# One multiply and one sum for three state pairs, and the fourth pair's sum last, in a selective-scan token loop

**Profile.** How to read it: one execution, slowest core, us unless ns; L and a number is a source line. 1 busy time by engine, 2 the same in 40 slices (tenths; PEclk the granted TensorE clock), 3 DMA queues, 4 the chain that set the end, 5 groups by cost and what they waited for, 6 DMA issues and landing times.

```text
span 2249.6 us, 42377 instructions
## 1 busy us (share of the span) xinstructions
PE 1936.6 (86%) x15732; PEld 1171.9 (52%) x15732; DVE 1391.2 (62%) x4000; ACT 888.0 (39%) x1526; POOL 397.7 (18%) x459
## 2 busy tenths in 40 slices
PE   4899987888877778899998637999999999889997
PEld 3577665555554555567776422333333333247776
DVE  5646346776567455522333737999999999933332
ACT  2444333443432444344432553444444444233332
POOL 1400000000000000000001332344444444410000
PEclk8899997888988787899999865555555555579999
DMA  5000021222202223200000453222222121300000
GB/s 182 1 1 0 0 61 37 60 51 40 86 0 61 48 55 61 51 1 0 0 0 19 136 121 49 52 45 47 49 45 53 41 55 40 107 4 5 5 5 5
DMA packets 181415, 94.43 MB, mean 42 GB/s; under 512 B 97824, under 2 KB 175056, under 8 KB 180432
## 3 DMA queue, kind: packets, MB, share of 16 engines
q1 hardware_dynamic: 180456, 92.13, 17.0%
q10 hardware_dynamic: 816, 0.39, 0.1%
HBM read 68.62 MB, written 23.49 MB: 41 GB/s over the span
## 4 chain that ended last, share of the span: by engine, by line
PE 41%; issue 25%; DVE 21%; DMA 5%; ACT 3%; SPq 2%; POOL 2%; DVEq 0%; POOLq 0%; ACTq 0%
PE bank L873 11%; PE bank L856 9%; DVE arena L1602 6%; DVE arena L1595 5%; PE bank L1294 3%; DVE arena L538 3%; PE bank L1264 2%; PE bank L1280 2%; DMA arena<-k_scr 2%; DMA arena<-arena 2%; PE bank L505 2%; ACT arena L1399 2%; PE bank L620 1%; SPq L777 1%; PE bank L1214 1%
## 5 line engine op out<-in xcount | busy, mean ns | idle before, releaser
L873 PEld LDWEIGHTS bank<-arena 128*128 128x128 f32 x3520 | 426.5, 199 | 55.5 <-issue 38.0
L873 PE MATMUL bank<-arena 128*128 128x128 f32 x3520 | 433.0, 283 | 14.8 <-DVE y L1091 12.9
L856 PE MATMUL bank<-normed_t,arena 128*128 128x512 f32 x896 | 413.3, 610 | 5.5 <-DVE arena L1020 4.4
L1399 ACT ACTIVATE arena<-bank 128x512 f32<-128x512 f32 x512 | 264.9, 604 | 348.3 <-PE bank L1264 348.0
L1088 DVE SCALAR_TENSOR_TENSOR y<-bank,gates,y 128x128 f32<-128x128 f32 x480 | 135.1, 345 | 335.8 <-PE bank L873 333.3
L1602 DVE TENSOR_TENSOR arena<-bank,arena 128x256 f32<-128x256 f32 (+1 forms) x683 | 316.3, 515 | 0.6 <-PE bank L1280 0.6
L1595 DVE TENSOR_TENSOR arena<-arena 128x512 f32<-128x512 f32 (+1 forms) x512 | 274.2, 577 | 41.9 <-ACT arena L1399 32.1
L1294 PE MATMUL bank<-arena 128*32 128x256 f32 x1878 | 275.9, 633 | 0.6 <-DVE arena L1602 0.6
L957 ACT ACTIVATE arena<-bank,f_b 128x512 f32<-128x512 f32 x256 | 174.6, 689 | 246.3 <-PE bank L856 244.3
L856 PEld LDWEIGHTS bank<-normed_t,arena 128*128 128x128 f32 x896 | 168.5, 196 | 188.4 <-issue 177.8
L538 DVE TENSOR_REDUCE arena<-bank 128x2 f32<-128x512 f32 (+1 forms) x256 | 148.0, 620 | 130.5 <-PE bank L508 85.6
(11 more groups left out here) (286 smaller groups left out, 2299.6 us busy)
## 6 DMA issues: line engine op xcount, KB each, us to landing
arena<-q_scr SPq DMA_DIRECT2D x48, 192.0 KB
arena<-k_scr SPq DMA_DIRECT2D x48, 192.0 KB
arena<-dtp_scr SPq DMA_DIRECT2D x192, 48.0 KB
arena<-up_scr SPq DMA_DIRECT2D x128, 72.0 KB
arena<-bp_scr SPq DMA_DIRECT2D x128, 36.0 KB
arena<-in_f_up SPq DMA_DIRECT2D x2, 2048.0 KB
arena<-in_f_down SPq DMA_DIRECT2D x2, 2048.0 KB
q_scr<-arena SPq DMA_DIRECT2D x8, 384.0 KB, 2.5
```

Source lines behind the costliest of these rows:

```text
L856: pe.matmul(bank[:, u % 4, :], up[:, u * P:(u + 1) * P], normed_t[:, :], start=True, stop=True)\
L873: m = pe.matmul(bank[:, 4 + i % 2, t_ * D:(t_ + 1) * D], hidden(k, i, f, slice(t_ * P, (t_ + 1) * P)), down[:, (h0 + f) * D:(h0 + f + 1) * ...
L1399: act.activation(to, bank[:, dg, :].rearrange("p (d x u) -> p x d u", d=8, u=2), ACT.Exp).then_inc(ss["decay"], 1)
```

**Timings so far.**

- time, median of 3 runs: 2253.41 us (2245.42 to 2255.29)
- the profiled execution's own time: 2251.43 us
- its span: 2249.6 us
- VectorE busy: 1391.2 us (62%)
- TensorE (matmul) busy: 1936.6 us (86%)
- GpSimd busy: 397.7 us (18%)
- the loop's sums, L1602: 316.3 us busy for 683 of them, 0.6 us idle before
- the loop's multiplies, L1595: 274.2 us busy for 512 of them, 41.9 us idle before
- first and last multiply of the loop start at: 1352.4 and 1978.8 us

**Reference program.**

```python
def step(h, inp):
    xt, Bt, Ct, dtt, det = inp
    A_bar = jnp.exp(A[None] * dtt[:, :, None])
    h = A_bar * h + dtt[:, :, None] * Bt[:, None, :] * xt[:, :, None]
    yt = jnp.einsum('bdn,bn->bd', h, Ct)
    return (h, yt)
# 256 tokens, d_inner 256, d_state 64
y = ys + D * x_conv
y = (y * jax.nn.silu(z)) @ W_out
```

**Modification.** Pairs 0 to 2 are multiplied in one operation of 768 columns and summed in one; the fourth pair's sum moves from the first to the last of the sums. The semaphore "h" now counts pairs 0 to 2 once per step, and those that need all four pairs wait for "h3".

```diff
@@ TensorE
                     if s_ and pp == 0:
-                        pe.wait_ge(ss["h"], 2 * s_ - 1 + pg)
+                        pe.wait_ge(ss["h3" if pg else "h"], s_)
@@
             def read_out(s_):
-                pe.wait_ge(ss["h"], 2 * (s_ + 1))
+                pe.wait_ge(ss["h3"], s_ + 1)
@@ ScalarE
                     if c >= 2:
-                        act.wait_ge(ss["h"], 2 * CH * (c - 1))
+                        act.wait_ge(ss["h3"], CH * (c - 1))
@@ VectorE
-                for n, of in enumerate((slice(0, 2), slice(2, 3))):
-                    if s_:
-                        dve.wait_ge(ss["h"], 2 * s_ - 1 + n)
-                    dve.tensor_tensor(hstate[:, s_ % 2, of, :], hstate[:, (s_ + 1) % 2, of, :], decay[c % 2][:, of, tt // 2, :, tt % 2], ALU.mult)\
-                       .then_inc(ss["ah"], 1)
+                of = slice(0, 3)
+                if s_:
+                    dve.wait_ge(ss["h"], s_)
+                dve.tensor_tensor(hstate[:, s_ % 2, of, :], hstate[:, (s_ + 1) % 2, of, :], decay[c % 2][:, of, tt // 2, :, tt % 2], ALU.mult)\
+                   .then_inc(ss["ah"], 1)
                 dve.wait_ge(ss["b"], s_ + 1)
                 drives = bank[:, 4:6, :].rearrange("p k c -> p (k c)").rearrange("p (a d) -> p a d", d=DI)
-                for of, ready, done in ((3, "ah3", "h3"), (slice(0, 2), "ah", "h"), (slice(2, 3), "ah", "h")):
-                    dve.wait_ge(ss[ready], s_ + 1 if of == 3 else 2 * s_ + 1 + of.start // 2)
+                for of, ready, done in ((slice(0, 3), "ah", "h"), (3, "ah3", "h3")):
+                    dve.wait_ge(ss[ready], s_ + 1)
                     now = state(s_, of)
                     dve.tensor_tensor(now, drives[:, of, :], now, ALU.add).then_inc(ss[done], 1)
@@ the DMA queue, before the last feed-forward weights
-                    sp.wait_ge(ss["h"], 2 * CH * (NCH - 1))
+                    sp.wait_ge(ss["h3"], CH * (NCH - 1))
```

**Effect.** New time over old: 1.0103, so slower.

| | before | changed |
|---|---|---|
| time, median of 4 runs each | 2249.41 us (2237.69 to 2255.29) | 2270.65 us (2265.19 to 2274.23) |
| ratio, 95% interval | | 1.0103 (1.0075 to 1.0132) |
| span of the profiled execution | 2249.6 us | 2272.4 us |
| first to last multiply of the token loop | 625.8 us | 649.2 us |
| GpSimd busy | 397.7 us | 488.9 us |

The change makes the kernel slower by 1.0%, 21 us. The whole difference lies in the token loop: the last step's multiply (before: the first of its two) starts 649.2 us after the first, 23.4 us more than before, and the spans differ by 22.8 us.

A forecast was written before the change was run, and what follows sets the result against it. VectorE was taken as the limit. A loss of 0.5 us a step beside GpSimd, less 0.04 us saved, over 256 steps adds 118 us: 2372 us predicted, between 2315 and 2405.

The forecast's parts named there:

- GpSimd's multiply will lie under VectorE's next multiply: Token loop: GpSimd's multiply of pair 3 starts about 0.2 us into VectorE's multiply, nearly all of it under that, both reading SBUF.
- That meeting costs VectorE 0.5 us in every step: Token loop: VectorE's multiply loses 0.5 us a step to GpSimd's; less the 0.04 us saved, 118 us over 256 steps.
- Two operations fewer save 0.04 us a step, since the dependent one starts 0.04 us late: VectorE's step in the token loop: 2.18 us with the merges, 0.04 less than now, about 10 us over 256 steps.
- TensorE does not bind: Token loop: TensorE's drive products have the whole next multiply to finish in, so they set no limit; no size given.
- Strongest other side: the slow first step was a start-up effect, or the engines slip past each other, 2243 us: Token loop: no loss from the meeting, only 0.04 us a step saved, about 2243 us; within 0.5% was given 0.06.

**Why the prediction was wrong: right in sign and engine, more than five times too large.**

**Main cause.** The change makes the kernel slower, 2270.65 us against 2249.41 (ratio 1.0103, 1.0075 to 1.0132), because the fourth pair's sum, now last, starts GpSimd's multiply next to VectorE's multiply, both reading two operands from SBUF, and one of the two engines has to wait for the other. In 45 of 256 steps VectorE has an operation of about 0.4 us to do first (gating or normalizing the chunk before, steps 3, 4 and 12 of 16), and GpSimd begins about 0.1 us ahead of it. VectorE's multiply then waits and takes 1.46 to 1.50 us instead of 0.95, 23.6 us in all. With GpSimd held back until VectorE's multiply was done, and nothing else changed, the kernel took 2247.75 us; with the fourth sum put back in first place and the merges kept, 2246.76.

**"GpSimd's multiply will lie under VectorE's next multiply."** Right. In a plain step it starts 0.22 us after VectorE's, and it takes 1.22 us on average where 0.73 was usual.

**"That meeting costs VectorE 0.5 us in every step", 118 us in the sum.** This step failed. The evidence was the first step of the loop before, where GpSimd's multiply took 1.25 us and VectorE's two together 1.56 instead of 1.03. I read it as a slowing that both share. It was one operation at a time: GpSimd waited for VectorE's first multiply, ran, and the second multiply waited for GpSimd. The changed kernel has no second multiply. GpSimd waits for the one of 768 columns and then runs under the sum, which reads the drive from PSUM and is not held up: the merged sum takes 0.96 us in every step, with GpSimd's multiply under it or already done, and in 211 steps the multiply took at most 1.06 us. The 0.5 us was the right price for the wrong kernel: with the order alone changed and the two multiplies kept, the kernel took 2350.92 us, 104 above the one before. In the changed kernel the price falls due only behind a VectorE operation of about 0.4 us (steps 3, 4 and 12 of a chunk of 16), which lets GpSimd begin about 0.1 us ahead; where it begins 0.49 us ahead (step 8), only about 0.1 us.

The Trainium skill, page SBUF — State Buffer, section Who interferes with whom, has this rule: a VectorE instruction with two SBUF inputs contends with a GpSimd instruction that reads SBUF, and the port pair that they share is an exclusive lock. Of VectorE's two-port modes it says that whoever issues first has the pair for the whole instruction, and the other fully blocks. The traces here agree, for operations with two SBUF inputs too: VectorE at 0.95 us and GpSimd at 1.32 where VectorE is first, 1.50 and 0.78 where GpSimd is.

**"Two operations fewer save 0.04 us a step, since the dependent one starts 0.04 us late."** Wrong in sign for a plain step. The 0.04 us of gap came from a pair of gating operations at the end of the loop; the multiply and the sum that needs it are 0.10 us apart, in every step. So a plain step takes 2.27 us, not 2.18, against 2.20 before. The kernel before with only its two sums of pairs 0 to 2 merged shows the price alone, 2.33 us a plain step against 2.20: 0.5% slower (1.0052, 1.0029 to 1.0076) with an operation less. The merges did give something back elsewhere. The kernel before lost about 0.5 us at step 0 of each chunk, where both engines wait for the decays, start together, and GpSimd gets between the two multiplies (1.57 us for them); one long multiply took 0.96 us there. In step 12 another GpSimd operation got between the two in the same way, and they took 1.25 us. With GpSimd held back, plain steps are 0.06 to 0.08 us dearer than before the change, and steps 0 and 12 are 0.47 and 0.21 us cheaper (2.29 and 2.26 us). Over a chunk of 16 steps that cancels, and the kernel took 0.9995 of the time before (0.9974 to 1.0016). The merges with the fourth sum left in first place came out level as well, at 0.9989 (0.9968 to 1.001).

**"TensorE does not bind."** Right: the sums wait 11.0 us for the drives in the whole loop, 12.3 before, and the multiplies wait 6.6 us for the read-out, 9.7 before.

**"Strongest other side: the slow first step was a start-up effect, or the engines slip past each other, 2243 us."** It was neither: the first step's loss came back in every plain step once the order was changed with two multiplies, and in the changed kernel the engines do meet in most steps, only that there GpSimd is the one that waits. That the true time lies between the forecast and this case bears neither out.

**What to carry to other kernels.**

Where VectorE and GpSimd both read two SBUF operands, ask who starts first and how long the operation is: the later one waits for the rest of the other, so a late GpSimd costs VectorE nothing under one long operation, and most of its own length (0.5 us of 0.73 here) between two short ones. Let GpSimd wait for VectorE's two-SBUF-operand work and run under work that reads PSUM. And count dependencies before operations: merging the operation that stood between a producer and its consumer cost 0.18 us of start delay to save about 0.05 of work (a plain step went from 2.20 to 2.33 us).

**What the runs showed of the hardware that was not expected.**

- The exclusion goes by instruction, even between two that follow each other without a gap: with two multiplies in a row GpSimd, waiting since 0.25 us, ran between them (1.02 us for its operation); with one it had to wait to the end (1.32 us).
- In this loop a VectorE operation that needs the one before it starts 0.10 us after that one's end, 0.18 us later than an independent one. Between the two gating operations at the end of the loop the same gap was 0.04 us. Why it is smaller there was not tried. The Trainium skill, page VectorE: DVE Perf Modes, section The DRAIN you can't avoid, has a semaphore after each of a chain of copies costing nothing extra. The products and sums of this case differ: 0.08 us of overlap where an operation does not wait for the one before it and 0.10 us of gap where it does, and for them the measurement decides; copies were not run here.
